# A graph-network and expert kernel: rows of the expert tiles loaded through ScalarE's DMA queue, and each pair's first expert tile placed ten steps later

### Which function is being tuned?

```python
def _L0_gnn_ref(v, edge_weight, epsilon, w1, b1, g1, beta1, w2, b2, g2, beta2, src, dst):
    msgs = v[src] * edge_weight[:, None]
    agg = jax.ops.segment_sum(msgs, dst, num_segments=v.shape[0])
    h = agg + epsilon * v
    h = jax.nn.relu(_layer_norm(h @ w1.T + b1, g1, beta1))
    h = jax.nn.relu(_layer_norm(h @ w2.T + b2, g2, beta2))
    return h
...
    xe = xn[None, :, :] * ln_g[:, None, :] + ln_b[:, None, :]
    h = jax.nn.gelu(jnp.einsum('end,edh->enh', xe, W1) + b1[:, None, :], approximate=False)
    y = jnp.einsum('enh,ehd->end', h, W2) + b2[:, None, :]
    y_tok = jnp.transpose(y, (1, 0, 2))
    sel = jnp.take_along_axis(y_tok, top_idx[:, :, None], axis=1)
    out = (weights[:, :, None] * sel).sum(axis=1)
...
x = x + _L0_gnn_ref(_layernorm(x, axis=-1), edge_weight, ...)
x = x + _L0_ffn_ref(_layernorm(x, axis=-1)[None], ...)[0]
```

### What was edited?

`load_rows` now takes the engine. For tiles of all pairs but the last two (`pair_of[j] < NS`, with NS = 23), ScalarE issues the load in its own DMA queue at the place `turn - 8`, after waiting there for the pair's tile list, the appended rows and a free buffer of `x_in`; before, SyncE issued it at `turn - 6`. The tiles of the last two pairs stay on SyncE. `FIRST_MOE` goes from 76 to 86, so that each such pair's first expert tile has its turn ten steps later, and its other tiles with it.

```diff
--- before.py
+++ after.py
@@ -23,7 +23,7 @@
 X_RING = 6
 W_RING = 3
 B_RING = 3
-FIRST_MOE = 76
+FIRST_MOE = 86
 LATE_MOE = 62
 AMONG = 36
 MOE_EVERY = 14
@@ -290,6 +290,18 @@
         def edge_steps(i):
             return min((i + 1) * WINDOW, ET)
 
+        def load_rows(eng, j):
+            q = plan.pair_of[j]
+            eng.wait_ge(s_appended, 16 * E * plan.sorted_upto[min(q, NS - 1) + 1])
+            for n in range(NS, q + 1):
+                eng.wait_ge(s_sent[n % 2], 16 * ROUTED * len(plan.pairs[n]))
+            if q >= MAYBE_FROM:
+                eng.wait_ge(s_pad_rows, 16 if q < NQ - 1 else 16 * (E + 1))
+            if j >= X_RING:
+                eng.wait_ge(s_added, 16 * (j - X_RING + 1))
+            at = eng.value_load(row_list[0:1, j:j + 1], min_val=0, max_val=E * CAP)
+            eng.dma_start(x_in[:, j % X_RING, :], queue[bass.ds(at, P), :]).then_inc(s_xin[j % X_RING], 16)
+
         @block.sync
         def _(sp):
             def load_x(g):
@@ -373,18 +385,6 @@
                             n = sp.value_load(at_queue[0:1, k:k + 1], min_val=0, max_val=E * CAP)
                             sp.dma_start(queue[bass.ds(n, P), :], stage[i][bass.ds(source, P), :]).then_inc(s_appended, 16)
 
-            def load_rows(j):
-                q = plan.pair_of[j]
-                sp.wait_ge(s_appended, 16 * E * plan.sorted_upto[min(q, NS - 1) + 1])
-                for n in range(NS, q + 1):
-                    sp.wait_ge(s_sent[n % 2], 16 * ROUTED * len(plan.pairs[n]))
-                if q >= MAYBE_FROM:
-                    sp.wait_ge(s_pad_rows, 16 if q < NQ - 1 else 16 * (E + 1))
-                if j >= X_RING:
-                    sp.wait_ge(s_added, 16 * (j - X_RING + 1))
-                at = sp.value_load(row_list[0:1, j:j + 1], min_val=0, max_val=E * CAP)
-                sp.dma_start(x_in[:, j % X_RING, :], queue[bass.ds(at, P), :]).then_inc(s_xin[j % X_RING], 16)
-
             def load_weights(j):
                 sp.wait_ge(s_list, plan.pair_of[j] + 1)
                 e = sp.value_load(expert_list[0:1, j:j + 1], min_val=0, max_val=E - 1)
@@ -407,8 +407,9 @@
                 if j == 0:
                     sp.wait_ge(s_tables, 1)
                 load_weights(j)
-                yield at - 6
-                load_rows(j)
+                if plan.pair_of[j] >= NS:
+                    yield at - 6
+                    load_rows(sp, j)
                 yield at + 3
                 load_bias(j)
 
@@ -517,6 +518,10 @@
 
             def tile_work(j):
                 at = plan.spots[j]
+                if plan.pair_of[j] < NS:
+                    yield at.turn - 8
+                    act.wait_ge(s_list, plan.pair_of[j] + 1)
+                    load_rows(act, j)
                 yield at.scale
                 act.wait_ge(s_list, plan.pair_of[j] + 1)
                 scale_rows(j)
```

### What does the profiler show before the change?

The page is one execution under the profiler, slowest core; times in us unless marked ns, Lnnn a source line. Parts: engine busy times, 40 slices in busy tenths (PEclk is TensorE's granted clock), DMA queues, the critical chain, the costliest instruction groups (busy, mean ns, idle before and its releaser), DMA issues.

```text
span 2533.9 us, 40927 instructions
## 1 busy us (share of the span) xinstructions
PE 1998.2 (79%) x9926; PEld 1606.4 (63%) x9926; DVE 1281.4 (51%) x4835; ACT 662.2 (26%) x1586; POOL 1718.9 (68%) x1728
## 2 busy tenths in 40 slices
PE   0778768788779779778779779788779798787697
PEld 0345436577668667657568658567667677666686
DVE  6355445465456546536446446445546366454311
ACT  4101102123223223213223213323313223222442
POOL 1777777777777777777777777676777777774111
PEclk9677879899999989889899889889989898998799
DMA  9954554666666666674666666675775766665363
GB/s 306 316 153 125 158 163 140 196 195 206 205 190 193 208 196 174 210 213 133 205 187 183 208 195 184 189 208 161 206 205 173 207 179 205 198 189 157 115 191 101
DMA packets 225484, 476.88 MB, mean 188 GB/s; under 512 B 42336, under 2 KB 140256, under 8 KB 219488
## 3 DMA queue, kind: packets, MB, share of 16 engines
q0 software_dynamic: 92592, 225.96, 33.3%
q1 hardware_dynamic: 131504, 247.16, 29.9%
q10 hardware_dynamic: 1152, 1.07, 0.1%
HBM read 426.62 MB, written 95.33 MB: 206 GB/s over the span
## 4 chain that ended last, share of the span: by engine, by line
PE 28%; SPq 22%; DVE 15%; DMA 15%; issue 12%; POOL 4%; ACT 2%; ACTq 1%; DVEq 1%; POOLq 0%
SPq L374 8%; PE up L727 7%; PE window L631 7%; SPq L372 6%; SPq L373 6%; DMA expert_queues<-sorted_rows 5%; PE down_bank L738 5%; POOL gathered L562 4%; PE node L673 3%; DMA sorted_rows<-rows 3%; DVE select L867 3%; DMA gathered<-normed_nodes,src_sb 3%; DMA x_in<-expert_queues 2%; PE node L707 1%; DVE n_stats L917 1%
## 5 line engine op out<-in xcount | busy, mean ns | idle before, releaser
L562 POOL DMA_INDIRECT gathered<-normed_nodes,src_sb x1612 | 1545.1, 958 | 591.7 <-issue 497.7
L631 PE MATMUL window<-gathered,select 128*128 128x256 f32 x3224 | 972.2, 423 | 197.5 <-DMA gathered<-normed_nodes,src_sb 135.0
L867 DVE TENSOR_SCALAR select<-const,rel_sb,wgt_sb 128x128 f32<-128x128 f32 x1612 | 534.1, 365 | 883.7 <-PE window L631 844.4
L631 PEld LDWEIGHTS window<-gathered,select 128*128 128x128 f32 x3224 | 614.6, 208 | 429.5 <-issue 232.3
L727 PEld LDWEIGHTS up<-xt,w_now 128*128 128x128 f32 x3296 | 413.1, 200 | 54.0 <-ACT xt L503 44.6
L727 PE MATMUL up<-xt,w_now 128*128 128x128 f32 x3296 | 422.9, 285 | 28.9 <-ACT xt L503 28.9
L738 PE MATMUL down_bank<-w_all,hid_t 128*128 x1648 | 394.2, 383 | 12.7 <-ACT hid_t L514 11.5
L738 PEld LDWEIGHTS down_bank<-w_all,hid_t 128*128 128x128 f32 x1648 | 310.5, 191 | 63.7 <-issue 24.3
L514 ACT ACTIVATE hid_t<-up,small 128x128 f32<-128x128 f32 x824 | 233.3, 370 | 257.1 <-PE up L727 252.9
L587 POOL DMA_INDIRECT out<-y_sb,goes_to x103 | 165.5, 1607 | 197.5 <-DVE y_sb L1109 171.9
L503 ACT ACTIVATE xt<-xt_bank,small 128x128 f32<-128x128 f32 x206 | 83.1, 453 | 510.6 <-issue 444.3
(11 more groups left out here) (162 smaller groups left out, 1356.3 us busy)
## 6 DMA issues: line engine op xcount, KB each, us to landing
w_now<-expert_w SPq DMA_DIRECT2D x103, 1024.0 KB
expert_queues<-sorted_rows SPq DMA_DIRECT2D x360, 130.0 KB
gathered<-normed_nodes,src_sb POOLq DMA_INDIRECT x1612
x_in<-expert_queues SPq DMA_DIRECT2D x103, 130.0 KB, 4.2
bias<-expert_b SPq DMA_DIRECT2D x103, 128.0 KB, 5.1
sorted_rows<-rows SPq DMA_DIRECT2D x45, 260.0 KB, 3.4
w_all<-expert_w SPq DMA_DIRECT2D x8, 1024.0 KB, 16.7
w_all<-x SPq DMA_DIRECT2D x7, 896.0 KB, 11.8
```

What stands on the lines that cost most here:

```text
L562: pool.indirect_dma_start(gathered[:, n % RING, :], None, x_scratch, bass.IndirectOffsetOnAxis(ap=src_sb[:, n:n + 1], axis=0)).then_inc(s_ ...
L631: nc.tensor.matmul(window[i % 2][:, 0:D], select[:, n % SELS, :], gathered[:, n % RING, :], start=(n % WINDOW == 0), stop=(n + 1 == edge_s ...
L867: dve.tensor_scalar(select[:, n % SELS, :], iota, rel_sb[:, n:n + 1], wgt_sb[:, n:n + 1], ALU.is_equal, ALU.mult).then_inc(s_select, 1)
```

### How long did it take before?

| | before |
|---|---|
| time, median of 3 runs | 2532.1 us (2525.58 to 2534.15) |
| profiled execution | 2535.7 us, span 2533.9 us |
| TensorE matmul busy | 1998.2 us, 79% of the span |
| VectorE busy | 1281.4 us, 51% |
| ScalarE busy | 662.2 us, 26% |
| GpSimd busy | 1718.9 us, 68% |
| mean granted TensorE clock | 0.898 |
| chain that ended last, largest shares | PE 28%, SyncE's queue 22%, DVE 15%, DMA 15%, issue 12% |

### Faster or slower?

Change in run time: -2.7%.

| | before | after |
|---|---|---|
| time, median of 4 runs | 2532.27 us (2525.58 to 2534.15) | 2461.76 us (2460.31 to 2463.76) |
| span of the profiled execution | 2533.9 us | 2460.3 us |
| mean granted TensorE clock | 0.898 | 0.921 |
| last gather starts at | 2310.1 us | 2244.5 us |
| from there to the end | 223.8 us | 215.8 us |

The ratio is 0.9727, 95% interval 0.9708 to 0.9746: 70.5 us faster.

The account below looks back on a forecast made before the run. The prediction took GpSimd's gathers to set the pace between 1000 and 2200 us, with TensorE also near its limit and binding the tail. Sum: 2532 - 52 + 6 = 2486 us, range 2445 to 2528.

Parts of the forecast that it names:

- Most of the stops for the expert rows go: TensorE, 1000 to 2200 us: most of its 143.0 us of stops for each pair's first expert tile should go.
- ten steps to be about the longest stop: Append chain on SyncE: ten steps give 12.6 us or more, about the longest stop of 12.5 us, so it finishes before the turn.
- the place in SyncE's list as an aid: Load of the expert rows: it also no longer stands behind SyncE's other issues; no size given.
- GpSimd sets the pace: 1000 to 2200 us: GpSimd gathers up to 16 steps ahead and sets the pace, so TensorE's stops do not cost one for one.
- GpSimd's idle time: Cap on the gain: GpSimd's idle time, 80.5 us from 1000 to 2200 us, and 94.0 us over all gathers.
- the 55%: Share of the 94.0 us over all gathers taken as gain, about 55% or 52 us; the rest stays.
- output tiles: GpSimd, 1000 to 2200 us: 12.4 us of waits for an output tile, counted in its idle time there.
- The tail: After the last gather, bound by TensorE: ten of a tile's 14 steps move there and cost 6 us.
- The way to a slower kernel: ScalarE, held for the appended rows, delays GELUs and norms; 2548 us with the longer tail; chance of slower 0.09.

### Why was the prediction right, and where its steps were not?

**The main cause.** The kernel before ran at the period of a loop through SyncE: the sorted rows of a pair are staged, appended by 16 DMAs of about 1.94 us each on SyncE, then read back as expert tiles, and TensorE, working in order, cannot reach the next pair's sorted rows before its turn with these tiles. One turn of the loop in the kernel before (a pair's first sorting product on TensorE, the load of its first expert tile on SyncE, that tile's turn, the next pair's first sorting product):

```profile
1458.31 1.14 PE L707 MATMUL node<-rows,hidden 128*128 128x260 f32 x4 [0.32 <-DVE hidden L1046]
...
1510.34 0.35 SPq L386 DMA_DIRECT2D x_in<-expert_queues  x1
...
1512.80 0.69 PE L715 MATMUL xt_bank<-const,x_in 128*128 128x128 f32 x2 [11.38 <-DMA x_in<-expert_queues]
...
1549.92 1.15 PE L707 MATMUL node<-rows,hidden 128*128 128x260 f32 x4 [0.30 <-DVE hidden L1046]
```

From the sorting product to the turn it took 54.5 us, the last 11.38 of them a stop, and 37.1 us from the turn to the next sorting product, 91.6 us in all. That the loop binds is shown by lengthening it: with 0.57 us more for each append the kernel before took 2695.0 us, 171 us more, of 205 us added. The change gives the loop slack at two points, and both are needed. The ten steps let the chain finish before the first tile's turn. Taking the loads out of SyncE's list keeps the later tiles' loads from standing among the next pair's appends, where the ten steps would put them. The ten steps alone took 2522.71 us against 2520.2 (152.6 us of stops for expert rows, now at the fourth tile); the other queue alone took 2530.04 (170.7 us of stops behind the norm that ScalarE was held before); both took 2461.76 against 2532.27. An earlier place for the loads on SyncE does the second part's work as well (2458.94 us, below).

**The forecast** was 2486 us, faster, with 2445 to 2528 as the range; 2461.76 lies in it. The gain was 70.5 us where 46 was forecast.

**"Most of the stops for the expert rows go": right.** They went from 195.2 us to 2.1 over the execution. The prediction held ten steps to be about the longest stop and so the main part of the cure, with the place in SyncE's list as an aid. That step was wrong: the ten steps without the second part are worth nothing, and the second part is not an aid but the other half. The prediction reckoned with the first tile of each pair alone; where the move puts the loads of the other three tiles was not looked up.

**"GpSimd sets the pace" in the kernel before: wrong.** It sets it in the kernel after. If the ring of 16 gathers had been what a stop had to outlast, a ring of 12 would have cost the kernel before some 60 us or more (an estimate: its waits for the ring were expected to rise from 94 us to 160 or more); it took 2514.34 us against 2520.2. GpSimd's idle time was nevertheless a sound cap: a loop that no longer binds gives way to the next limit, and that is GpSimd. After the change, three 64-step periods took 1432.47 - 1167.90 = 264.6 us between first sorting products, 88.2 us each; 64 gathers at 0.946 + 0.30 us and four output adds at 1.61 + 0.30 make 87.4. Before, the same three took 90.8 each.

**The size of the gain: too small by two terms.** The cap was read as GpSimd's 94.0 us of waits for the gather ring, of which 55% (52 us) was taken. These waits fell by 55.0, close to the share taken; but no row was given for the 55%, so that it came out is partly luck. GpSimd also waited 17.7 us for output tiles, which the prediction named for the stretch from 1000 to 2200 us and left out of the sum, and they fell to nothing. With 6.5 us less busy time and 13.3 us more of issue, the last gather came 65.6 us sooner.

**The tail: wrong in sign.** The prediction added 6 us, because ten of a tile's 14 steps of work move past the last gather. From the last gather to the end it took 8.0 us less, 215.8 against 223.8. The work did move (16 matmuls, 4.9 us more after the last pair's first product), but that stretch took 202.1 us against 201.3: TensorE had gaps in it. The stretch ahead of it, from the last gather to that product, became 8.8 us shorter. TensorE had 59 matmuls to do there against 75, at a granted clock of 0.95 against 0.80, and waited 4.0 us against 6.4 for VectorE at the end of it. The kernel before had its last stop for expert rows, 9.5 us, some 24 us ahead of the last gather. That this stop had left TensorE with the 16 matmuls more is likely and not shown, and how much of the 8.8 us is the clock's was not isolated.

**The way to a slower kernel** that the prediction named was that ScalarE, held for the appended rows, delays other work. With the load ten steps later it had no cost that the rows show. TensorE's waits for ScalarE's scaled expert rows did rise, from 28.9 to 75.2 us, but with the ten steps alone and the loads on SyncE they were 100.0, so the queue is not needed for that rise. Without the ten steps the prediction's way is exactly what happens: at the old place TensorE's waits behind the norm rose from 22.8 to 170.7 us. The Trainium skill, DMA: Bandwidth & Descriptors, section "Anatomy of one DMA — SWDGE (gpsimd) path", says in its account of that path that DMA engines do not wait on semaphores, and that any such wait is done by the issuing sequencer before dispatch. The trace of that run agrees for a load on ScalarE's queue: the ScalarE operation behind the load followed 0.38 us after it, after 23.70 us idle.

**Not the queue, and not the clock.** With the ten steps and the loads still on SyncE, but 18 steps ahead of the turn instead of 6, the kernel took 2458.94 us, ratio 0.9746 against 0.9727. The Trainium skill, DMA: Bandwidth & Descriptors, section "Issuing engines are not separate DMA queues", says that issuing from several engines only saves time on the sequencers. That run agrees with it. The mean granted clock rose from 0.898 to 0.921, but TensorE's busy time did not fall with it: it was 1998.2 us before and 2012.5 after. The up product's mean went from 285 to 290 ns and the down product's from 383 to 391, and the mean of an edge step's product from 423 to 420. Nor did TensorE's own speed bind, as it waited 227.5 us for gathers, 135.0 before.

**What stays open.** The changed kernel still has little slack to the appends: with 0.57 us more for each it lost about 107 us. The rows point to the bias loads, which stayed in SyncE's list: VectorE's waits for them rose from 93.3 to 299.1 us. A kernel with the bias loads moved too was not run. Why the kernel before with 12 gather buffers is 0.3% faster also stays open.

### What carries over to other kernels?

An engine that issues DMAs in a fixed order is a queue of waits: when work is moved by some steps, look up for each of its loads which waits and issues it will stand behind, not only for the load that stops today. Where a wait sits in a loop from one stage to the next, the wait's size says little of what the loop costs; lengthen one link by a known amount and see how much of it reaches the end. Two parts of a change that each gain nothing can together gain all of it, so undoing one part tells what is needed, not what it is worth.

### What did the runs show that was not expected?

- Taking four of 16 gather buffers away from the kernel before made it 0.3% faster (0.9958 to 0.9988), and cut its stops for expert rows from 195.2 to 63.6 us without a gain to match.
- One more register load from SBUF on SyncE, 0.57 us, in front of each of 360 appends added 171 us to 2524 us: so small an operation was on the path that set the time.
- TensorE's busy time did not fall at a higher mean granted clock (1998.2 us at 0.898, 2012.5 us at 0.921): the up and down products' rows became longer (285 to 290 ns and 383 to 391 ns), an edge step's product's shorter (423 to 420 ns). Why was not followed up.
